# Node work of two graph layers between the edge quads, with balanced column halves and full-height table matmuls

## The chip, the core and the metric

The kernel runs on one core of one Trainium2 chip, in float32. The metric is the device time of one execution in microseconds (us), less is better. Engines are named as the profile names them: PE (TensorE, with PEld for its weight loads), DVE (VectorE), ACT (ScalarE), POOL (GpSimd) and SP (SyncE, which issues most DMAs).

## The reference, cut to what matters

Two message-passing layers over the same graph: 6250 nodes with 160 features (64 scalars and 32 vectors of 3) and 200000 edges sorted by destination. Layer 1 has the same form as layer 0 with 8 edge features, 64 hidden units, and an angle per node. Of layer 0:

```python
s0, s1 = _fctp_scalar_attr(x0, x1, z, W_sc0, W_sc1)
h0, h1 = _fctp_scalar_attr(x0, x1, z, W_l1_0, W_l1_1)
h = jax.nn.silu(edge_features @ W_fc1 / np.sqrt(NEF))
w = h @ W_fc2 / np.sqrt(RN)
e0 = h0[edge_src]
e1 = h1[edge_src]
m0a = w0 * e0 * y0
m0b = w3 * jnp.einsum('eui,ei->eu', e1, y1) / np.sqrt(3.0)
m1a = (w1 * e0)[:, :, None] * y1[:, None, :]
m1b = w2[:, :, None] * (e1 * y0[:, :, None])
ns = jax.ops.segment_sum(mid_s, edge_dst, num_segments=N) * inv
nv = jax.ops.segment_sum(mid_v, edge_dst, num_segments=N) * inv
o0, o1 = _fctp_scalar_attr(ns, nv, z, W_l2_0, W_l2_1)
...
x = _layernorm(x + _L0_gnn_ref(...), axis=-1)
x = _layernorm(x + _L1_gnn_ref(...), axis=-1)
```

Layer 1 returns `jnp.cos(angle) * scfeat + jnp.sin(angle) * conv`, with the angle from the summed scalars.

## The kernel before, in words

The program has five stages in a row, with a barrier over all engines between them: setup, edges of layer 0, nodes of layer 0, edges of layer 1, nodes of layer 1.

**Setup.** PE makes the table of transformed node features h0, h1 for layer 0 (tab_pe, with table_mm, L466 and L467: two matmuls a tile of 128 nodes, 50 tiles, 64 and 96 rows high), ACT scales it by z (L493), POOL stores it to HBM in ten stores (L498). DVE works out, for each quad of four edge tiles, the base row of its window of 48 destination rows. SP writes zeros over the whole accumulator in HBM (zero_rows, L435, 1.12 MB each, ten per layer) and loads weights. A flag says whether all quads fit their windows; if not, the slow general path is taken in place of the edge stage.

**Edges.** There are 392 quads a layer. POOL gathers the four tiles' source rows from the table by indirect DMA (L565, one per tile); a gather of quad k+4 waits for the message of quad k, since there are four buffers (edge_pool, wait on s.msg). PE computes the MLP: L593 (fc1, two quads at a time, on two row groups) and L572 (fc2, four matmuls of 192 columns), ACT the silu between them (L638). DVE builds the one-hot times edge attribute (L719) and the products of weights and gathered rows (L693 to L698). PE sums a quad into its window by one-hot matmuls in two column halves of the array, 256 columns in one half and 192 in the other (L612), adds the row carried over from the quad before (L619), ACT evacuates (L661) from one of two accumulator banks, and SP stores the 48 rows to the accumulator in HBM, one quad after the other (L537, L538). Each matmul in float32 shows as two rows in the trace, a transpose as one.

**Nodes.** Ten chunks of five tiles, with two buffers. SP loads the summed rows, x and x transposed. PE transposes the sums (L888) and multiplies: L897 (64 rows high) and L898 (96 rows high) for the self connection, L904 for the sums (four matmuls, the last one 64 rows high). DVE (layer 0, L950) or ACT (layer 1, L967) copies the transposed rows, DVE adds the residual (L1108) or works out the angle's sine and cosine in a chain of small operations (L1072 to L1089, the eight of L1087 among them) and blends (L1092, L1097), ACT squares and takes the root (L979, L991), DVE normalises (L1122). In layer 0 PE then transposes the new x (L927, L928) and makes the table of layer 1 (table_mm again); POOL stores both (L1146, L1147, L498) and copies x (L1142), and SP zeroes the accumulator of layer 1. Each engine's order is written out by hand.

## Time and profile before

| | us |
|---|---|
| median of 3 runs | 4459.38 |
| lowest, highest | 4444.87, 4460.27 |
| the profiled execution | 4439.59 |
| its span, first to last instruction | 4437.4 |

Busy in that span: PE 3940.3 us (89%), PEld 2842.1 (64%), DVE 2550.2 (57%), ACT 982.0 (22%), POOL 3012.2 (68%). Busy time of an engine counts its instructions, also where nothing waits for them. The mean granted TensorE clock is 0.979 of the full one (2.4 GHz). In a timeline row the first number is the start in us from the span's beginning, the second the length; x32 means that 32 instructions are merged, and the brackets hold the idle time before and what ended it.

### The profile page before, as it was taken

What the parts mean: (1) busy time and instruction counts of PE and PEld (TensorE: products, weight loads), DVE (VectorE), ACT (ScalarE), POOL (GpSimd) and SP (SyncE); (2) the same over time, 40 slices, a digit from 0 to 9 for tenths busy, and PEclk for the clock granted to TensorE, in tenths of its full rate; (3) what the DMA queues carried; (4) which work ended last, traced back from release to release, by engine and by line L of the source; (5) the groups of instructions that cost most, each with busy time, mean ns of one, the idle gap of its engine ahead of it and who ended that gap; (6) DMA issues with size and microseconds to landing.
All of it is one profiled execution on the core that took longest, in us unless ns stands there. A gap on an engine that the chain in (4) does not pass through costs nothing.

```text
span 4437.4 us, 120326 instructions
## 1 busy us (share of the span) xinstructions
PE 3940.3 (89%) x38160; PEld 2842.1 (64%) x38160; DVE 2550.2 (57%) x6979; ACT 982.0 (22%) x2681; POOL 3012.2 (68%) x3202
## 2 busy tenths in 40 slices
PE   7988888888888888887989889998998889998988
...
DMA packets 307563, 425.89 MB, mean 96 GB/s; under 512 B 86898, under 2 KB 239318, under 8 KB 307390
## 3 DMA queue, kind: packets, MB, share of 16 engines
...
q8 instruction: 23, 0.38, 0.0%
...
q14 instruction: 22, 0.18, 0.0%
...
## 4 chain that ended last, share of the span: by engine, by line
POOL 54%; issue 31%; PE 11%; DMA 1%; POOLq 1%; DVE 0%; SPq 0%; ACT 0%; DVEq 0%; ACTq 0%
POOL work L565 54%; PE ps L904 3%; PE ps L888 1%; PE ps L467 1%; PE ps L466 1%; PE ps L898 1%; PE ps L897 1%; DMA work<-x_t 1%; PE ps L612 1%; PE ps L572 1%; POOLq L286 0%; DMA work<-table,work 0%; PE ps L593 0%; PE ps L927 0%; POOLq L209 0%
## 5 line engine op out<-in xcount | busy, mean ns | idle before, releaser
L565 POOL DMA_INDIRECT work<-table,work x3136 | 2965.3, 946 | 966.5 <-issue 954.4
L612 PE MATMUL ps<-work 128*48 128x96 f32 (+1 forms) x25088 | 1545.0, 267 | 413.3 <-DVE work L698 404.6
L612 PEld LDWEIGHTS ps<-work 128*48 128x48 f32 x25088 | 1365.6, 124 | 652.1 <-issue 570.2
L572 PEld LDWEIGHTS ps<-w2s,work 100*128 100x128 f32 (+1 forms) x6272 | 1001.0, 189 | 485.0 <-issue 480.1
L572 PE MATMUL ps<-w2s,work 100*128 100x192 f32 (+1 forms) x6272 | 1233.1, 338 | 1.3 <-ACT work L638 1.3
L719 DVE SCALAR_TENSOR_TENSOR work<-ps,dst_win,y_all 128x192 f32<-128x192 f32 x3136 | 1087.6, 408 | 181.2 <-PE ps L572 180.1
L693 DVE TENSOR_TENSOR work<-ps,work 128x256 f32<-128x256 f32 x784 | 332.7, 424 | 1376.4 <-DMA work<-table,work 1375.3
L638 ACT ACTIVATE work<-ps 100x512 f32<-100x512 f32 (+1 forms) x784 | 466.0, 595 | 2187.4 <-PE ps L593 1957.9
L661 ACT ACTIVATE work<-ps 128x256 f32<-128x256 f32 x784 | 296.1, 378 | 803.1 <-PE ps L619 796.2
L619 PE MATMUL ps<-work 112*1 112x256 f32 (+1 forms) x3128 | 464.7, 351 | 0.0
L593 PE MATMUL ps<-attr_sb,w1s 12*100 12x512 f32 (+1 forms) x1568 | 430.5, 625 | 18.7 <-DMA attr_sb<-attr 18.7
L694 DVE TENSOR_TENSOR work<-ps,work 128x384 f32<-128x384 f32 x784 | 428.9, 547 | 0.0
L698 DVE TENSOR_TENSOR work<-ps,work 128x384 f32<-128x384 f32 x784 | 428.4, 546 | 0.0
L696 DVE TENSOR_TENSOR work<-ps,work 128x256 f32<-128x256 f32 x784 | 324.6, 414 | 0.0
L593 PEld LDWEIGHTS ps<-attr_sb,w1s 12*100 12x100 f32 (+1 forms) x1568 | 87.9, 145 | 187.7 <-issue 187.7
L904 PE MATMUL ps<-lin2s,work 128*128 128x161 f32 (+3 forms) x800 | 153.7, 324 | 1.6 <-DVE work L950 0.9
L619 PEld LDWEIGHTS ps<-work 112*1 112x1 f32 x3128 | 72.1, 81 | 105.1 <-issue 4.5
L904 PEld LDWEIGHTS ps<-lin2s,work 128*128 128x128 f32 (+1 forms) x800 | 123.9, 198 | 20.4 <-issue 18.4
L1152 POOL DMA_DIRECT2D out<-work x10 | 8.7, 868 | 178.8 <-DVE work L1122 178.8
L648 ACT ACTIVATE work<-src_all 128x8 int32 (+1 forms) x392 | 81.4, 208 | 143.5 <-DMA work<-table,work 130.4
L1146 POOL DMA_DIRECT2D x_t<-work x10 | 5.7, 574 | 135.7 <-ACT work L1009 135.7
L888 PE MATMUL ps<-ident,work 128*128 128x128 f32 (+1 forms) x400 | 64.0, 294 | 25.4 <-DMA work<-x_t 25.4
(109 smaller groups left out, 920.7 us busy)
## 6 DMA issues: line engine op xcount, KB each, us to landing
work<-table,work POOLq DMA_INDIRECT x3136
...
```

Source lines behind the costliest of these rows:

```text
L565: pool.indirect_dma_start(gath[:, GT * b + k, :], None, table[l], bass.IndirectOffsetOnAxis(ap=src_i[:, b, k:k + 1], axis=0)).then_inc(s.g ...
L572: ins = nc.tensor.matmul(ps_w[b][:, k, 0:WCOL], hid[0:L["hid"], b, k * P:(k + 1) * P], w2s[l][:, :], start=True, stop=True)
L593: nc.tensor.matmul(ps_hid[r][0:L["hid"], :], w1s[l][rows, :], attr[rows, b, :], start=True, stop=True).then_inc(s.fc1, 1)
L612: ins = nc.tensor.matmul(at[a], onehot[:, b, q, a * WIN:(a + 1) * WIN], m[a], start=q == 0 and a % 2 == 0, stop=end and a % 2 == 1, skip_g ...
L619: ins = nc.tensor.matmul(ps_acc[b][h * HALF:h * HALF + 1, 0:cols], carry[0:HALF + WIN, h, j:j + 1], flush[0:HALF + WIN, 1 - b, 0:cols], st ...
L638: return nc.scalar.activation(hid[0:L["hid"], b, :], ps_hid[b][0:L["hid"], :], ACT.Silu, scale=L["fc1_scale"])
L693: v.tensor_tensor(p0[:, :, 0:S0], w[:, :, 0:S0], h0, mult)
L694: v.tensor_tensor(p0[:, :, S0:FEAT].rearrange("p t (i u) -> p t i u", i=3), w[:, :, S0:BLK].unsqueeze(2).to_broadcast([P, QT, 3, V0]), h1, ...
L696: v.tensor_tensor(p1[:, :, 2:5:2, :], w[:, :, BLK:BLK + S0].rearrange("p t (a c) -> p t a c", c=V0), h0.rearrange("p t (a c) -> p t a c", ...
L698: return v.tensor_tensor(p1[:, :, 0:7:3, :], w[:, :, BLK + S0:WCOL].unsqueeze(2).to_broadcast([P, QT, 3, V0]), h1, mult)
L719: v.scalar_tensor_tensor(onehot[:, b, q, :].rearrange("p (a w) -> p a w", a=4), ps_iota[b].unsqueeze(1).to_broadcast([P, 4, WIN]), dst_win ...
L904: ins = nc.tensor.matmul(o[:, at:at + cols], mid_t[0:n_q, k, q * P:(q + 1) * P], lin2s[l][0:n_q, q, :], start=l == 1 and q == 0, stop=q == ...
```

## The change

- The node work has no stage of its own. It is cut into 17 chunks of three tiles (the last has one tile), and each chunk is spread over twelve edge quads: after each quad step j every engine runs its hook(c, j). The first 216 quads have no node work; chunks 0 to 13 lie beside the next 168 quads, the first part of chunk 14 beside the last 7, and the rest comes after the edges (chunks_left). A chunk may start once all edges of its nodes are summed; the device checks this for the given edges together with the windows, and otherwise takes the general path.
- 391 quads are run instead of 392, the last with three tiles; 49 node tiles instead of 50.
- The sums are five matmuls a tile instead of four, with 224 columns in either half. There is one accumulator bank instead of two, so sums(k) starts only after the evacuation of k-1; the free bank (ps_node) serves all node work. The carry matmuls have 48 columns of weights instead of 1, and write all rows of the window.
- The accumulator is not zeroed any more, but for its last 256 rows.
- In layer 1 fc1 writes the hidden units of tiles 0, 1 and 2, 3 to two halves of the partitions, so that silu covers 128 partitions x 256 and fc2 alternates between two row halves.
- The table matmuls take 128 features of a tile at full height with a block-diagonal weight, and the other 32 features of three tiles in one matmul 96 rows high. In the node work the 64 scalars of x are transposed together with the sums, as columns 448 to 511, so that the self connection's scalar part falls in the last full-height matmul.
- All stores and loads of the node work are issued by SP, between its stores of sums: in layer 0 four loads at j=0, two stores at j=2 and one at j=3; in layer 1 four loads and one store (j=4). The copy of x goes from POOL to ACT (keep). In layer 1 ACT copies the results back to ps_node (back) before DVE blends them. POOL issues gathers only.
- In the setup x transposed is loaded whole, in seven DMAs, and the table's stores have four buffers.

```diff
-CH = 5
-NCH = 10
-NT = CH * NCH
...
+NQ = -(-E // (QT * P))
+LAST_TILES = -(-(E - (NQ - 1) * QT * P) // P)
...
+LOW = FEAT + S0
+ACC = 2 * LOW
+PAIR = 7 * V0
+
+CH = 3
+NC = -(-TILES // CH)
+STEPS = 12
+FIRST = 18
+LOOPED = 14
+LEFT = NQ - STEPS * (FIRST + LOOPED)
+KC = 5
+BANK = 7
...
-        ps_acc = [ps[:, 6 + b, 0:LOW] for b in range(2)]
+        ps_acc = ps[:, 6, 0:LOW]
+        ps_node = ps[:, BANK, :]
...
+        def quads(eng, step, hook):
+
+            for j in range(QT):
+                step(0, j)
+            with eng.Fori(1, STEPS // QT * FIRST) as it:
+                for j in range(QT):
+                    step(it, j)
+
+            def steps_of(c, n):
+                for j in range(n):
+                    step((c + FIRST) * (STEPS // QT) + j // QT, j % QT)
+                    hook(c, j)
+            steps_of(0, STEPS)
+            with eng.Fori(1, LOOPED) as c:
+                steps_of(c, STEPS)
+            steps_of(LOOPED, LEFT)
+
+        def chunks_left(hook):
...
+        def table_mm(out, xa, xb, l, n):
+            for i in range(n):
+                nc.tensor.matmul(out[:, i * FEAT:i * FEAT + P], xa[:, i * P:(i + 1) * P], lin1a[l][:, :],
+                                 start=True, stop=True)
+            return nc.tensor.matmul(out[:, 0:n * FEAT].rearrange("p (i f) -> p i f", f=FEAT)[:, :, P:FEAT],
+                                    xb[0:n * V0, :], lin1b[l][0:n * V0, 0:n * V0], start=True, stop=True)
+
...
+        def fc1_mm(l, r, src):
+
+            rows = slice(r * V0, r * V0 + layers[l]["nef"])
+            w = w1s[l][rows, :]
+            if l == 0:
+                return nc.tensor.matmul(ps_hid[r][0:100, :], w, src[rows, :], start=True, stop=True)
+            for h in range(2):
+                ins = nc.tensor.matmul(ps_hid[r][h * HALF:(h + 1) * HALF, 0:2 * P], w,
+                                       src[rows, h * 2 * P:(h + 1) * 2 * P], start=True, stop=True)
+            return ins
+
+        def silu(l, b):
+            rows, cols = ((100, QT * P), (P, 2 * P))[l]
...
+        def fc2_mm(l, b):
+            for q in (0, 1, 2, 3) if l == 0 else (0, 2, 1, 3):
+                rows, at = (slice(0, 100), q) if l == 0 else (slice(q // 2 * HALF, (q // 2 + 1) * HALF), q % 2)
+                ins = nc.tensor.matmul(ps_w[b][:, q, 0:WCOL], hid[rows, b, at * P:(at + 1) * P], w2s[l][rows, :],
...
+            m = prod1[:, b, q, :].rearrange("p (a c) -> p a c", c=V0)
+            return ((0, 0, 0, FEAT, prod0[:, b, q, :]), (2, 1, 0, BLK, m[:, 2:5, :]), (1, 0, FEAT, S0, m[:, 2:5:2, :]),
+                    (3, 1, BLK, BLK, m[:, 2:7:2, :]), (1, 1, 2 * BLK, V0, m[:, 0, :]))
...
+            def sums(it, j):
+
+                k, b = QT * it + j, j % 2
                 first = isinstance(k, int) and k == 0
-                wait(pe, s.evac, k - 1)
+                wait(pe, s.evac, k)
                 pe.wait_ge(s.msg, k + 1)
-                low, up = ps_acc[b][0:WIN, :], ps_acc[b][HALF:HALF + WIN, :]
-                at = (low[:, 0:FEAT], low[:, FEAT:LOW], up[:, 0:BLK], up[:, BLK:UP])
-                for q in range(QT):
-                    m, end = moving(b, q), first and q == QT - 1
-                    for a in (0, 2, 1, 3):
-                        ins = nc.tensor.matmul(at[a], onehot[:, b, q, a * WIN:(a + 1) * WIN], m[a],
-                                               start=q == 0 and a % 2 == 0, stop=end and a % 2 == 1,
-                                               skip_group_check=True)
+                n = tiles_in(it, j)
+                for q in range(n):
+                    end = first and q == n - 1
+                    for a, h, c, w, m in terms(b, q):
+                        ins = nc.tensor.matmul(ps_acc[h * HALF:h * HALF + WIN, c:c + w],
+                                               onehot[:, b, q, a * WIN:(a + 1) * WIN], m,
+                                               start=q == 0 and c == 0, stop=end, skip_group_check=True)
                 if not first:
-                    wait(pe, s.evac, k)
                     pe.wait_ge(s.carry, it + 1)
-                    for h, cols in enumerate((LOW, UP)):
-                        ins = nc.tensor.matmul(ps_acc[b][h * HALF:h * HALF + 1, 0:cols], carry[0:HALF + WIN, h, j:j + 1],
-                                               flush[0:HALF + WIN, 1 - b, 0:cols], start=False, stop=True,
+                    for h in range(2):
+                        ins = nc.tensor.matmul(ps_acc[h * HALF:h * HALF + WIN, :], carry[0:HALF + WIN, h, j, :],
+                                               flush[0:HALF + WIN, 1 - b, :], start=False, stop=True,
                                                skip_group_check=True)
                 ins.then_inc(s.seg, 1)
 
-            fc1(0, 0, 0)
...
+            def hook(c, j):
+                n, n1 = tiles_of(c), tiles_of(c - 1)
+                if j == 0 and n:
+                    loads(c, n)
+                if l == 0 and n1:
+                    if j == 2:
+                        turned_store(c - 1, n1)
+                    elif j == 3:
+                        table_store(c - 1, n1)
+                if l == 1 and n1 and j == 4:
+                    out_store(c - 1, n1)
+            return hook
...
+                    pe.wait_ge(s.mid_in, IN_INC * (c + 1))
+                    wait(pe, s.tab if l == 0 else s.pre, c if l == 0 else CH * c)
+                else:
+                    pe.wait_ge(s.pre if l == 0 else s.lin_o, CH * c + i)
+                for q in range(4):
+                    ins = nc.tensor.transpose(ps_node[:, q * P:(q + 1) * P], mid[:, i, q * P:(q + 1) * P], ident[:, :])
+                ins.then_inc(s.turned, 1)
+
+            def lin(c, i):
+                pe.wait_ge(s.mid_t, CH * c + i + 1)
+                L = layers[l]
+                at, cols = L["at"], L["cols"]
+                nc.tensor.matmul(ps_node[:, 0:FEAT], xt_v[:, i * P:(i + 1) * P], scvs[l][:, :], start=True, stop=False,
+                                 skip_group_check=True)
+                for q in range(3):
+                    nc.tensor.matmul(ps_node[:, at:cols], mid_t[:, q * P:(q + 1) * P], lin2s[l][:, q, :],
+                                     start=False, stop=False, skip_group_check=True)
+                nc.tensor.matmul(ps_node[:, 0:cols], mid_t[:, 3 * P:4 * P], lin3s[l][:, :], start=False, stop=True,
+                                 skip_group_check=True).then_inc(s.lin, 1)
+
+            def xturn(c, n):
+                pe.wait_ge(s.x, c + 1)
+                for i in range(n):
+                    nc.tensor.transpose(ps_node[:, i * P:(i + 1) * P], xn_a[:, i, :], ident[:, :])
+                nc.tensor.transpose(ps_node[0:n * V0, 3 * P:4 * P], xn_f[:, CH * P:CH * P + n * V0], ident[:, :]).then_inc(s.xturn, 1)
+
+            def rows(c, n):
+                pe.wait_ge(s.xt, c + 1)
+                table_mm(ps_node, nx_a, nx_b, 1, n).then_inc(s.tab_mm, 1)
+
+            def hook(c, j):
+                n, n1 = tiles_of(c), tiles_of(c - 1)
+                if j < 2:
+                    if l == 0 and n1:
+                        (xturn, rows)[j](c - 1, n1)
+                elif (j - 2) // 2 < n:
+                    (turn, lin)[j % 2](c, (j - 2) // 2)
+            return hook
...
+            def hook(c, j):
+                n, n1 = tiles_of(c), tiles_of(c - 1)
+                if j in (2, 4, 6) and (j - 2) // 2 < n:
+                    mid_copy(c, (j - 2) // 2)
+                if l == 0:
+                    if n1 and j < 2:
+                        (xt_copy, tab_copy)[j](c - 1, n1)
+                    if n and j == 9:
+                        stats(c, n)
+                    elif n and j == 11:
+                        keep(c, n)
+                else:
+                    if j in (3, 5, 7) and (j - 3) // 2 < n:
+                        evac(c, (j - 3) // 2)
+                    if j >= 9 and j - 9 < n:
+                        back(c, j - 9, n)
+                    if n1 and j == 1:
+                        stats(c - 1, n1)
+            return hook
...
+            def blend(c, i):
+                link, count = links(c, SINES + i)
+                dve.wait_ge(s.back, CH * c + i + 1)
+                if i == 0:
+                    wait(dve, s.root, c)
+                link(v.scalar_tensor_tensor(pre[:, i, :], ps_node[:, 0:FEAT], st[:, 14, i:i + 1], x_row(c, i), mult, add))
+                v.scalar_tensor_tensor(pre[:, i, :], ps_node[:, FEAT:2 * FEAT], st[:, 13, i:i + 1], pre[:, i, :],
+                                       mult, add, accum_out=st[:, 0, i:i + 1]).then_inc(s.pre, 1)
+
+            def hook(c, j):
+                n, n1 = tiles_of(c), tiles_of(c - 1)
                 if l == 0:
+                    if j in (4, 6, 8) and (j - 4) // 2 < n:
+                        residual(c, (j - 4) // 2)
+                    if n and j == 8:
+                        mean(c, n)
+                    elif n and j == 10:
+                        finish(c, n)
                 else:
...
+                    if n and j == 9:
+                        turns_of(c, n)
+                    elif j in (10, 11) and j - 10 < n:
+                        blend(c, j - 10)
+                    if n1 and j == 0:
+                        if n1 > 2:
+                            blend(c - 1, 2)
+                        mean(c - 1, n1)
+                    elif n1 and j == 2:
+                        finish(c - 1, n1)
+            return hook
+
...
+        def layers_program(eng, edge, general, node, end=lambda eng, l: None):
 
             phase_barrier(eng)
             outside = eng.value_load(flag_i[0:1, 0:1], min_val=0, max_val=1)
             for l in range(2):
                 with eng.If(outside == 0):
-                    edge(eng, l)
+                    edge(eng, l, node(eng, l)) if node else edge(eng, l)
+                    end(eng, l)
                 with eng.Else():
                     general(eng, l)
-                phase_barrier(eng)
-                node(eng, l)
+                    general_barrier(eng, l)
+                    if node:
+                        chunks_all(eng, node(eng, l))
+                    end(eng, l)
```

## Rows read from the trace of the kernel before

**Rows 1.** Windows: stretch, length, busy PE, PEld, DVE, ACT, POOL, then clock.

```profile
0.00:88.30 88.30, 66.40 (x204) 50.49 (x204) 19.41 (x54) 21.60 (x54) 9.42 (x16) 1.00 0.85 290
88.30:2061.90 1973.60, 1752.30 (x18028) 1259.71 (x18028) 1187.24 (x3136) 413.47 (x1077) 1482.62 (x1568) 1.00 0.35 87
2061.90:2284.90 223.00, 200.20 (x1100) 150.53 (x1100) 70.10 (x220) 66.15 (x262) 28.88 (x40) 0.89 0.54 177
2284.90:4260.20 1975.30, 1771.59 (x18028) 1266.94 (x18028) 1189.43 (x3139) 408.77 (x1079) 1482.64 (x1568) 0.98 0.34 86
4260.20:4437.40 177.20, 149.79 (x800) 114.39 (x800) 84.01 (x430) 72.05 (x211) 8.68 (x10) 0.86 0.35 112
```

**Rows 2.** Chain of waits of the page, by engine.

```profile
POOL 54%; issue 31%; PE 11%; DMA 1%; POOLq 1%; DVE 0%; SPq 0%; ACT 0%; DVEq 0%; ACTq 0%
```

**Rows 3.** Timeline, POOL, gathers: first and last of each layer (start us, us).

```profile
88.34 1.02 POOL L565 DMA_INDIRECT work<-table,work  x1 [5.49 <-ACT work L648]
...
2047.33 0.95 POOL L565 DMA_INDIRECT work<-table,work  x1 [0.32 <-issue]
...
2285.96 1.02 POOL L565 DMA_INDIRECT work<-table,work  x1 [6.31 <-ACT work L648]
...
4245.08 0.95 POOL L565 DMA_INDIRECT work<-table,work  x1 [0.30 <-issue]
```

**Rows 4.** Groups by shape, 500 to 1500 us, POOL: busy, mean ns | idle before.

```profile
L565 POOL DMA_INDIRECT work<-table,work x801 | 757.4, 946 | 244.0 <-issue 244.0
```

**Rows 5.** Timeline, PE, one quad with L593 (start us, us).

```profile
1001.74 1.92 PE L612 MATMUL ps<-work 128*48 128x160 f32 x32 [1.10 <-DVE work L698]
1003.59 0.59 PE L619 MATMUL ps<-work 112*1 112x256 f32 x4
1004.11 1.10 PE L593 MATMUL ps<-attr_sb,w1s 12*100 12x512 f32 x4
1005.15 1.57 PE L572 MATMUL ps<-w2s,work 100*128 100x192 f32 x8
1006.77 1.92 PE L612 MATMUL ps<-work 128*48 128x160 f32 x32
```

**Rows 6.** Timeline, PE, a node tile of layer 0 at full clock.

```profile
2212.42 0.60 PE L888 MATMUL ps<-ident,work 128*128 128x128 f32 x4
2212.95 0.54 PE L897 MATMUL ps<-scs,work 64*128 64x160 f32 x2
...
2213.80 1.45 PE L904 MATMUL ps<-lin2s,work 128*128 128x160 f32 x8
```

**Rows 7.** Groups by shape, 4300 to 4420 us, nodes of layer 1.

```profile
L967 ACT ACTIVATE work<-ps 128x512 f32<-128x512 f32 x42 | 24.7, 588 | 0.6
...
L1097 DVE SCALAR_TENSOR_TENSOR work<-work 128x160 f32<-128x160 f32 x43 | 13.9, 383 | 0.3
...
L1087 DVE SCALAR_TENSOR_TENSOR work<-work 128x10 f32<-128x10 f32 x64 | 10.9, 170 | 2.2
...
L991 ACT ACT_TABLE_LOAD x1 | 1.3, 1283 | 0.0
```

**Rows 8.** Timeline of the setup: table matmuls, and the last store.

```profile
60.05 0.69 PE L466 MATMUL ps<-lin1s,work 64*128 64x64 f32 x2
...
61.34 0.69 PE L466 MATMUL ps<-lin1s,work 64*128 64x64 f32 x2
...
81.97 0.87 POOL L498 DMA_DIRECT2D table<-work  x1 [5.77 <-ACT work L493]
```

**Rows 9.** Timeline, PE, L904 of a node tile at the low clock.

```profile
2082.32 1.81 PE L904 MATMUL ps<-lin2s,work 128*128 128x160 f32 x6
```

**Rows 10.** Timeline, nodes of layer 0: normalising on VectorE, stores on POOL.

```profile
2238.06 1.46 DVE L1122 TENSOR_SCALAR work<-work 128x160 f32<-128x160 f32 x5
2238.84 0.56 POOL L1146 DMA_DIRECT2D x_t<-work  x1 [15.39 <-ACT work L1009]
2239.46 0.55 POOL L1147 DMA_DIRECT2D x_t<-work  x1
```

1033 lines of the change are left out of this document (464 added, 569 removed).

## The prediction

> **What bounds the kernel now.** I read the stages first: what each stretch of the span costs and which engine fills it. The windows by stage [rows 1] cut the span into setup (88.3 us), the edges of layer 0 (1973.6), the nodes of layer 0 (223.0), the edges of layer 1 (1975.3) and the nodes of layer 1 (177.2). In both edge stages PE has the largest busy figure (1752 and 1772 us), so a reader of shares would call it PE-bound. The chain of waits says otherwise [rows 2]: POOL work 54% and "issue" 31%, PE 11%. The gathers settle it. The first and last of a layer start at 88.34 and 2047.33, and at 2285.96 and 4245.08 [rows 3]; 1568 gathers in 1959.0 and 1959.1 us are 1.250 us each, and their group shows 0.946 us of work and 0.305 us of issue, with nothing else ahead of any of them [rows 4]. POOL never waits in an edge stage. So an edge quad (four gathers) costs 5.00 us whatever PE does, while PE does it in less.
>
> How much less decides this case. On PE [rows 5] a quad with the first layer of the MLP (L593) takes 1001.74 to 1006.77: sums 1.85, carry 0.52, L593 1.04, L572 1.57 with its small gaps to 1.62; 5.03 in all. Without L593 the same steps make 3.94. The mean is 4.48 of 5.00: 0.52 us free per quad, 6.2 us in twelve.
>
> In the node stages the gathers stand still and POOL has 29 and 9 us of work [rows 1]. These 400.2 us are what the change goes for.
>
> **The change, part by part.**
>
> *Five tiles fewer.* 391 quads with three tiles in the last are 1563 gathers a layer instead of 1568: 5 x 1.25 x 2 = 12.5 us off.
>
> *PE in an edge quad.* The two column halves run side by side: 32 rows carry 4 x 448 columns twice in 1.85 us, where the 8 rows of L572 with 192 columns take 1.57, about 1.02 ns a column, which would make 3.66 us in series; the wider half alone (2048) gives 2.09. So the wide half (256 columns) sets it. Balanced to 224: 1.85 x 224/256 = 1.62, carry 0.46. The price of a fifth matmul per tile isn't in any row. Lower bound: nothing. Upper bound: time goes by number, 1.85 x 20/16 = 2.31. I take 1.62, since rows of 160 and 96 columns differ in their pace now. Layer 0: 4.48 - 0.29 = 4.19 us a quad (upper end 4.88). In layer 1 L572 is split over two row halves. L593 already has two row groups, and 4 rows of 512 columns finish in 1.04 us, half of what they take in series, so row halves do overlap: 1.57 to about 0.8, L593 to between 0.55 and 1.04. A quad of layer 1 is then about 3.2 us (3.9 if the halves don't overlap).
>
> *PE in a chunk.* A node tile at full clock is 0.53 us of transposes, 0.47 for L897 (its neighbour L898 takes the same form; one of the two stays) and 1.45 for L904 [rows 6]: 2.45, times three 7.35. In layer 0 come four more transposes (0.53) and four table matmuls (0.9): 8.8 us. Twelve quads and a chunk are 12 x 4.19 + 8.8 = 59.1 us against POOL's 60.0. Layer 1: 12 x 3.2 + 8.3 (the wider last matmul) = 46.7. So layer 1 has air, and layer 0 just fits, within the error of my prices: by the upper end it would be 67.4, 7.4 us over, 104 us in 14 chunks. A gather of quad k+4 waits only for the message of quad k, so POOL tolerates a delay of some 10 us; a stall that PE makes up within a few quads costs nothing. I add 15 us for layer 0 and 5 for layer 1.
>
> *The other queues.* VectorE is busy 3.0 us in a quad; a chunk adds three residuals or six blends at 0.38, three to six normalising operations at 0.29 [rows 10], and in layer 1 the chain of 22 small links at 0.17 and a gap (4.2 us in one piece) [rows 7]: 8 us at most of the 24 free, delays inside the 10. ScalarE gets copies of 0.59, squares, and two table loads of 1.28 a chunk (Sqrt and back to Silu) [rows 7]; its evacuation must now be done before the next sums, since there is one accumulator bank, but L572 (1.57 us) stands between, which covers a copy of 0.59 and the evacuation. In layer 1 that cover shrinks to 0.8, and up to 0.5 us of PE's air goes at each of nine hooks: not seen. SP gets four loads and up to three stores a chunk between two stores of sums; the stores have one quad of slack in the double-buffered flush. POOL loses its stores and its copy of x to SP and ScalarE.
>
> *Setup.* The table loop is PE's: two matmuls per tile, 1.29 us a tile (60.05 to 61.34) [rows 8], by its pace the low clock, though the record says 1.00 there [rows 1], and 50 tiles with waits for loads last until the store at 81.97. The first gather comes 6.4 us behind that. New: six rows of 128 columns at about 0.22 (L904 at the low clock does six rows of 160 columns in 1.81 [rows 9], so 0.24 at 128 columns and somewhat less without its tail) and the 96-high one at 0.67, 2.0 us for three tiles, 33 us in all; zeroing of 11.2 MB is gone, so that the weights come earlier. Last store near 43, first gather near 49: 39 us off (20 to 50, the latter if the higher load brings the full clock).
>
> *Tails.* What is left after the last quad is chunk 14's end, chunk 15 and one tile of chunk 16, serial through one bank and at the low clock, since PE idles between steps (the clock of the node stages is 0.89 and 0.86 [rows 1]). Cold, a tile costs 0.9 transposes + 0.59 copy + 3.2 matmuls + 0.4 residual + 0.5 for hand-overs = 5.6. Layer 0: 11 until chunk 15 is loaded (in parallel with chunk 14's end), 17 for its tiles, 11 for statistics, turning back and table, 10 for chunk 16, 7 for store and barrier: 56 instead of 223, so 167 off. Layer 1: 14 for chunk 14, 31 for chunk 15 (with 4.2 of links and 5.7 of blends), 16 for chunk 16 and 7 to the end: 68 instead of 177, 109 off.
>
> *Sum.* 4437.4 - 12.5 - 39 - 167 - 109 + 20 = 4130 of span; the execution's own time is 2.2 above its span, so 4132. The profiled execution (4439.6) lies 20 us below the median of the three runs (4459.4) and 5 below the lowest; I add about half of that: **4140 us** as median, 7.2% below.
>
> **The rivals.**
>
> *PE sets the pace in layer 0's looped chunks.* For: 59.1 against 60.0 leaves no room for the drains when PE goes from 128 to 96 rows and back, or for a wait on the single node bank. Against: the slack of 10 us and the row pace above. 3 to 7 us a chunk, 42 to 98 in all: 4180 to 4240.
>
> *Slower: the clock in layer 1.* Layer 1's edges already have a granted clock of 0.98, layer 0's 1.00 [rows 1], with nearly the same busy time. The change leaves PE idle for a third of layer 1. If the clock then stays at 1.2 GHz, a quad is 6.4 us of PE instead of 5.0 and a chunk with its quads 93 instead of 60: 223 x 1.4 + 14 x 33 = 774 us, 4910. It decides from 42% of layer 1's quads on, where it eats the 320 us gained. Against: at the low clock PE is full again, and full PE ran at 1.00 in layer 0. The Trainium skill (TensorE: Matmul & The Clock Gate, What's actually happening) has the clock follow how busy PE was of late; by it the clock would come back, and the time stays at 4140.
>
> *The change doesn't do what it says.* The schedule is checked on the device, and a failed check takes the general path, with four serial scatters a quad (each a landing of over 2 us: 8 us more for 391 quads twice, over 10,000 us). Worked out from the reference's inputs, the bases stand at least 226 rows beyond each chunk's due row, step by 34 at most, and a quad spans 35 rows of the 48: it holds.
>
> **How the numbers follow.** Forecast 0.57, PE-bound layer 0 0.24, VectorE against POOL 0.08, tails or setup shorter by over 30 us 0.06, clock 0.04, general path 0.01. The range of 8 in 10 takes in the forecast with its bounds and PE's case: 4095 to 4240. A measurement of this kernel tells 0.5% (22 us) from no change; all cases but the last two are far beyond: faster 0.94, same 0.01, slower 0.05.
>
> **What would show it.** Right: first gather near 49 us; the gathers of a layer 1954 us from first to last, still 1.25 each with "issue" alone ahead; the sums at 1.6 us a quad with 40 rows in place of 32; from the last gather of layer 0 to the first of layer 1 about 72 us. PE-bound: waits of gathers on VectorE's messages in layer 0 from quad 216 on, PE without idle time there. Wrong: gather durations over 0.95 beside VectorE's links; a clock far below 0.98 in layer 1; sums of 2.3 us; tails over 100 us.

## The result, and the profile after

| | before | after |
|---|---|---|
| median, us | 4458.62 (4 runs) | 4082.68 (4 runs, 4078.90 to 4084.62) |
| the profiled execution | 4439.59 | 4084.62 |
| its span | 4437.4 | 4082.7 |

The changed kernel is faster: ratio 0.9162, 95% interval 0.9143 to 0.9181. The forecast was 4140 us with a range of 4095 to 4240; the time lies 12 us below the low end.

The windows of the changed kernel show where the 355 us of span went (columns as in [rows 1], then DMA share and GB/s). The stretches are setup, 216 quads of layer 0, its 14 chunks, its end, and the same for layer 1:

```profile
0.00:53.30 53.30, 24.39 (x136) 21.86 (x136) 20.85 (x65) 17.61 (x53) 13.50 (x23) 0.81 0.88 284
53.30:1143.30 1090.00, 936.75 (x11727) 715.36 (x11728) 659.11 (x1741) 224.17 (x599) 824.38 (x873) 0.99 0.32 88
1143.30:1983.30 840.00, 815.74 (x9798) 644.15 (x9796) 545.83 (x1539) 264.88 (x723) 635.27 (x672) 0.99 0.42 114
1983.30:2068.00 84.70, 57.84 (x469) 46.08 (x464) 24.68 (x83) 22.18 (x66) 17.94 (x19) 0.72 0.27 76
2068.00:3158.00 1090.00, 822.59 (x12152) 634.95 (x12154) 653.43 (x1742) 175.07 (x599) 824.17 (x873) 0.92 0.32 86
3158.00:3998.00 840.00, 723.27 (x9997) 556.26 (x9995) 594.49 (x1829) 228.55 (x705) 635.41 (x672) 0.92 0.39 106
3998.00:4082.70 84.70, 45.20 (x428) 33.50 (x424) 36.23 (x147) 23.16 (x62) 17.94 (x19) 0.75 0.22 64
```

POOL's busy time is the thing to see: 824 us in each first stretch and 635 in each chunk stretch, the same share of its time with and without node work. The gathers (timeline of POOL; they answer to [rows 3]) give the rest:

```profile
53.33 1.02 POOL L613 DMA_INDIRECT work<-table,work  x1 [5.30 <-ACT work L711]
...
2006.04 0.94 POOL L613 DMA_INDIRECT work<-table,work  x1 [0.30 <-issue]
2068.20 0.94 POOL L613 DMA_INDIRECT work<-table,work  x1 [61.21 <-ACT work L711]
...
4020.60 0.94 POOL L613 DMA_INDIRECT work<-table,work  x1 [0.30 <-issue]
```

1563 gathers in 1952.7 us and in 1952.4: 1.250 each, as before. The group of all of them answers to [rows 4]:

```profile
L613 POOL DMA_INDIRECT work<-table,work x3126 | 2955.1, 945 | 1018.4 <-issue 932.1 <-ACT work L711 79.0 <-DVE work L764 7.3
```

61.2 and 5.3 us of the 79 behind L711 are the two stage starts; what is left is the usual 0.3 us put down to another cause. So no gather was late. Saved are 35.0 us in the setup (88.34 to 53.33), 176.4 between the layers (238.6 to 62.2), 130.2 at the end (192.3 to 62.1) and 13.0 by five gathers fewer a layer: 354.6 of 354.7.

PE's quad in layer 0 (timeline; answers to [rows 5]) and in layer 1:

```profile
606.36 1.72 PE L680 MATMUL ps<-work 128*48 128x160 f32 x37 [1.29 <-DVE work L764]
607.90 0.35 PE L686 MATMUL ps<-work 112*48 112x224 f32 x1
607.91 0.32 PE L680 MATMUL ps<-work 128*48 128x96 f32 x3
608.07 0.56 PE L686 MATMUL ps<-work 112*48 112x224 f32 x3
608.55 1.10 PE L627 MATMUL ps<-attr_sb,w1s 12*100 12x512 f32 x4
609.59 1.57 PE L641 MATMUL ps<-w2s,work 100*128 100x192 f32 x8
...
2601.18 1.72 PE L680 MATMUL ps<-work 128*48 128x160 f32 x37 [1.97 <-DVE work L764]
...
2603.38 0.66 PE L629 MATMUL ps<-attr_sb,w1s 8*64 8x256 f32 x8
2603.97 0.92 PE L641 MATMUL ps<-w2s,work 64*128 64x192 f32 x8
```

The sums are 40 rows now (37 and 3). Sums and carry (L686) last 606.36 to 608.55, 2.19 us; before they were 2.37 (1001.74 to 1004.11 in [rows 5]). In layer 1 the row halves cut L593's 1.04 to 0.59 and L572's 1.57 to 0.92.

In layer 0's chunks PE is all but full. Its waits there, of 840 us (line waited for: us in total, times, longest), and those in layer 1's chunks:

```profile
PE ps L680 <- DVE work L764: 20.3, 21, 3.3
PE ps L974 <- DMA work<-x_t: 3.9, 7, 1.3
...
PE ps L680 <- DVE work L764: 105.4, 62, 4.1
PE ps L974 <- DMA work<-x1b_t: 8.5, 6, 2.0
```

24 us in 14 chunks leave it 1.7 us of 60; layer 1 leaves 8.

### The profile page after: what moved, and what is told of

It is laid out like the page before. It is cut to its first block, busy times and chain, and to the rows that moved or that the text cites. A ratio compares the mean times of both kernels' runs of the same rounds, so it can differ in the third digit from the quotient of the medians.

```text
span 4082.7 us, 132241 instructions
## 1 busy us (share of the span) xinstructions
PE 3425.8 (84%) x44688; PEld 2652.2 (65%) x44688; DVE 2534.6 (62%) x7140; ACT 955.6 (23%) x2805; POOL 2968.6 (73%) x3149
## 4 chain that ended last, share of the span: by engine, by line
POOL 42%; issue 26%; PE 21%; DMA 4%; DVE 4%; ACT 1%; POOLq 1%; ACTq 0%; DVEq 0%; SPq 0%
POOL work L613 42%; PE ps L680 8%; PE ps L641 4%; DMA work<-table,work 3%; PE ps L686 2%; PE ps L984 2%; PE ps L974 1%; PE ps L627 1%; PE ps L981 1%; PE ps L986 1%; DVE work L764 1%; DVE work L760 1%; DMA table<-work 1%; PE ps L629 1%; DVE work L785 1%
## 5 line engine op out<-in xcount | busy, mean ns | idle before, releaser
L680 PE MATMUL ps<-work 128*48 128x96 f32 (+3 forms) x31260 | 1570.1, 255 | 552.8 <-DVE work L764 543.5
L641 PE MATMUL ps<-w2s,work 100*128 100x192 f32 (+1 forms) x6256 | 983.5, 349 | 1.1 <-ACT work L635 1.1
L641 PEld LDWEIGHTS ps<-w2s,work 100*128 100x128 f32 (+1 forms) x6256 | 756.4, 192 | 349.7 <-issue 346.0
L759 DVE TENSOR_TENSOR work<-ps,work 128x256 f32<-128x256 f32 (+1 forms) x782 | 329.7, 422 | 979.2 <-DMA work<-table,work 978.6
L724 ACT ACTIVATE work<-ps 128x224 f32<-128x224 f32 x782 | 278.7, 356 | 2045.1 <-PE ps L686 1979.2
L686 PE MATMUL ps<-work 112*48 112x224 f32 x3120 | 581.8, 373 | 0.0
L764 DVE TENSOR_TENSOR work<-ps,work 128x384 f32<-128x384 f32 (+1 forms) x782 | 428.6, 548 | 0.0
L760 DVE TENSOR_TENSOR work<-ps,work 128x384 f32<-128x384 f32 (+1 forms) x782 | 428.3, 548 | 0.0
L762 DVE TENSOR_TENSOR work<-ps,work 128x256 f32<-128x256 f32 (+1 forms) x782 | 324.6, 415 | 0.0
L686 PEld LDWEIGHTS ps<-work 112*48 112x48 f32 x3120 | 281.8, 131 | 0.0
L627 PE MATMUL ps<-attr_sb,w1s 12*100 12x512 f32 x782 | 218.3, 633 | 11.5 <-DMA attr_sb<-attr 11.5
L629 PE MATMUL ps<-attr_sb,w1s 8*64 8x256 f32 x1564 | 133.6, 411 | 5.8 <-DMA attr_sb<-attr 5.8
L629 PEld LDWEIGHTS ps<-attr_sb,w1s 8*64 8x64 f32 x1564 | 41.5, 134 | 81.8 <-issue 81.8
L711 ACT ACTIVATE work<-src_all 128x8 int32 (+1 forms) x392 | 82.9, 212 | 47.1 <-DMA work<-table,work 31.7
```

What stands on the lines that cost most here:

```text
L627: return nc.tensor.matmul(ps_hid[r][0:100, :], w, src[rows, :], start=True, stop=True)
L641: ins = nc.tensor.matmul(ps_w[b][:, q, 0:WCOL], hid[rows, b, at * P:(at + 1) * P], w2s[l][rows, :], start=True, stop=True)
L680: ins = nc.tensor.matmul(ps_acc[h * HALF:h * HALF + WIN, c:c + w], onehot[:, b, q, a * WIN:(a + 1) * WIN], m, start=q == 0 and c == 0, sto ...
L686: ins = nc.tensor.matmul(ps_acc[h * HALF:h * HALF + WIN, :], carry[0:HALF + WIN, h, j, :], flush[0:HALF + WIN, 1 - b, :], start=False, sto ...
L724: nc.scalar.activation(flush[:, b, :], ps_acc, ACT.Copy).then_inc(s.evac, 1)
L759: v.tensor_tensor(p0[:, :, 0:S0], w[:, :, 0:S0], h0, mult)
```

## The experiments

Each was run beside the kernel before; in brackets stand the ratio to it and its 95% interval. All start from the changed kernel. In the code, c and j are the chunk and the step. "A chunk" is twelve quads with their node work.

**The place.** e1 keeps every form and undoes the placing.

```diff
 def steps_of(c, n):
     for j in range(n):
         step((c + FIRST) * (STEPS // QT) + j // QT, j % QT)
-        hook(c, j)
...
 def chunks_left(hook):
+    chunks_all(None, hook)
```

> The changed kernel with its node work placed behind the edges of each layer instead of between the quads; all else stays. If the gain came from the place: in the tails of the changed kernel a chunk took 24.6 us in layer 0 and 25.2 in layer 1, so 14.4 more of them in series cost 14.4 x 24.6 = 354 and 14.4 x 25.2 = 363 us: about 4800 us, more than the kernel before, whose node stages were 223 and 177 us with two banks and chunks of five. If it came from the form of the node work and the placing hides little that was not short already: within 100 us of the changed kernel's 4083.

4785.34 us (1.0779, 1.0751 to 1.0807). The gathers of a layer took 1953.0 us, and 407.6 and 411.8 us lay behind them. The place alone is worth 703 us, nearly twice the gain: chunks of three tiles through one bank are a slow node stage by themselves (400 us before [rows 1]), which the placing hides.

**How near PE is to its limit.** e2 gives the sums their four matmuls and the wide half back. Its last term is summed in a wrong place, so its output is not the reference's.

```diff
-return (..., (1, 0, FEAT, S0, m[:, 2:5:2, :]), (3, 1, BLK, BLK, m[:, 2:7:2, :]), (1, 1, 2 * BLK, V0, m[:, 0, :]))
+return (..., (1, 0, FEAT, BLK, m[:, 2:7:2, :]), (3, 1, BLK, BLK, m[:, 2:7:2, :]))
```

> The changed kernel with the sums again as four matmuls of 256 and 192 columns (the last term is summed in a wrong place, so the output is not the reference's). If the wider half sets the time of the sums, they and the carry go from 2.20 to 2.4 us or more per quad. The changed kernel's PE waits only 24 us in the 840 us of layer 0's chunks, 1.7 us a chunk; 12 x 0.2 to 0.3 us more leaves it 0.7 to 1.8 us short in each of 14 chunks, so 10 to 25 us less some 10 of slack: 4083 to 4100, the excess in layer 0's chunks alone. If the number of matmuls sets it, the sums get shorter with four in place of five, and the time stays at 4083.

4085.46 us (0.9203, 0.9179 to 0.9227), no difference that can be told. Timeline of PE:

```profile
607.13 1.84 PE L680 MATMUL ps<-work 128*48 128x160 f32 x31 [1.23 <-DVE work L765]
...
609.42 1.10 PE L627 MATMUL ps<-attr_sb,w1s 12*100 12x512 f32 x4
```

Sums and carry last 2.29 us against 2.19: balance and fifth matmul together give 0.10 us a quad, and the 1.2 us a chunk still fit in the 1.7 that were free. The starts of single matmuls in the traces tell the two apart (medians of 180 quads of layer 0): one tile's sums follow the last tile's by 0.437 us before and in e2, and by 0.383 in the changed kernel, 0.88 of it, where 224/256 is 0.875. So the balance gives all of its eighth, 0.22 us in four tiles, and the fifth matmul costs nothing that shows; but from the start of the last row of 160 columns to the end of the carry it is 0.90 us instead of e2's 0.83, which takes a part of it back. e3 goes beyond what is free.

```diff
-nc.tensor.matmul(ps_node[:, 0:FEAT], xt_v[...], scvs[l][:, :], start=True, stop=False, ...)
+for r in range(3):
+    nc.tensor.matmul(ps_node[:, 0:FEAT], xt_v[...], scvs[l][:, :], start=True, stop=False, ...)
+    if r < 2:
+        for q in range(3):
+            nc.tensor.matmul(ps_node[:, at:cols], mid_t[...], lin2s[l][:, q, :], start=False, ...)
```

> The changed kernel with the self connection and three of the four matmuls of the sums (L981, L984) done three times over in every node tile (only the sums of the node features come out otherwise). 2 x (0.37 + 0.82) x 3 = 7.1 us of PE more in a chunk. Layer 0 had 1.7 us free in a chunk, so it would be 5.4 short, 14 x 5.4 = 76 us less some 10 of slack; layer 1 had 60 - 47 and stays. With 2.4 x 4 us (cold twice that) more in either tail: 4083 + 66 + 2 x 15 = about 4180. If PE is not near its limit in layer 0, only the tails: 4115.

4229.84 us (0.9525, 0.9498 to 0.9552). (Each pass starts the sums afresh, so they come out as before after all.) Layer 0 took 71.0 us longer from first to last gather, its chunks 65.1 us each instead of 60.0: 5.1 a chunk, against 5.4 expected. There is no slack to subtract where every chunk is short. The tails grew by 12.2 and 14.7 us. But layer 1 grew by 45.7 us too, where 13 us a chunk should have been free. That was not expected, and e4 led to the reason.

**Layer 1.** e4 undoes the row halves there.

```diff
-        if l == 0: return nc.tensor.matmul(ps_hid[r][0:100, :], w, src[rows, :], ...)
-        for h in range(2): ...
+        return nc.tensor.matmul(ps_hid[r][0:layers[l]["hid"], :], w, src[rows, :], ...)
```

> The changed kernel with fc1 and fc2 of layer 1 as before, on one row half. PE gets 1.57 - 0.92 + 1.04/2 - 0.59/2 = 0.87 us a quad back, layer 1's chunk goes from 723/14 = 51.7 to about 60: if 723 us (at a granted clock of 0.92) is what it needs, it is at the limit and may lose up to 10 us; if the clock goes up with the load, the chunk is 12 x 3.9 + 8.3 = 55 and the time stays at 4083, with a clock nearer to 1.0 in layer 1. If the row halves were what let the node work fit in layer 1: 14 x several us more, above 4120.

4140.03 us (0.9323, 0.9295 to 0.9347): 57 us lost, 52.6 of them in layer 1's gathers. PE was busy 800.75 of 840 us at a granted clock of 0.94, and still 50 us short. One place a chunk tells why. This is one of the two where it cost most (timeline, PE then VectorE):

```profile
3398.35 1.56 PE L636 MATMUL ps<-w2s,work 64*128 64x192 f32 x8
3402.26 3.28 PE L675 MATMUL ps<-work 128*48 128x160 f32 x38 [2.35 <-DVE work L759]
...
3409.24 3.28 PE L675 MATMUL ps<-work 128*48 128x160 f32 x38
...
3418.11 3.28 PE L675 MATMUL ps<-work 128*48 128x160 f32 x38
...
3423.32 1.80 PE L675 MATMUL ps<-work 128*48 128x160 f32 x38
```

```profile
3394.60 0.15 DVE L1132 TENSOR_TENSOR work<-work,z_all 128x3 f32<-128x3 f32 x1
...
3396.79 1.61 DVE L1147 SCALAR_TENSOR_TENSOR work<-work 128x6 f32<-128x6 f32 x8
...
3399.13 1.39 DVE L780 SCALAR_TENSOR_TENSOR work<-ps,dst_win,y_all 128x192 f32<-128x192 f32 x4 [0.34 <-DVE work L1149]
```

VectorE's chain of sine and cosine holds it from 3394.6 to 3399.1 while the next quad's one-hot matrices are due. PE waits 2.35 us, and then three sums in a row last 3.28 us instead of 1.80, at a granted clock of 0.50 where it was 1.00 before the wait. All 14 chunks have this wait (2.0 to 2.4 us), but not this price: behind two of them the clock was low for 20 us, behind three for 10, and behind the other nine for 3 to 7. e12 keeps e4's longer PE work and cuts the chain in two.

```diff
-                    if n and j == 9:
-                        turns_of(c, n)
+                    if n and j in (8, 9):
+                        turns_of(c, n, j - 8)     # links 1 to 9, then 10 to 22
```

> Layer 1 without row halves as in e4 (4140 us), and the chain of 22 links of VectorE cut into two parts, 9 links behind the quad before and the rest where all were. In e4 the chain made PE wait 2.35 us once a chunk (at 3399.9), and the granted clock was 0.50 for 13 to 20 us from there. If that wait and the clock behind it cost e4 its 52 us in layer 1's chunks, they go back to 1.25 us a gather: 4085 to 4095. If PE's load alone (800 busy in 840 us) is too much, it stays at 4140.

4090.03 us (0.9199, 0.9162 to 0.9236): 50 of the 57 us are back, though PE's work is the same. In layer 1's chunks PE's waits for VectorE fell from 32.4 us (in 14, the longest 2.4) to

```profile
PE ps L675 <- DVE work L759: 14.4, 22, 3.6
```

and the granted clock there rose from 0.94 to 0.98. That the wait and the clock behind it were the cost is shown. An estimate of the shares: over layer 1's chunks the clock was low for 116 us in e4 and for 27 in e12, and PE does about half its work in such time (sums in 3.28 us instead of 1.80), so some 44 us of work; its waits for VectorE over all of e4's chunks (34.8 us) fell by 20. The clock is about two thirds. e19 is the same cut in e3 (both diffs above).

> e3 (more PE work in each node tile, 4230 us) with VectorE's chain in two parts. In e3 layer 1 lost 45 us in its chunks with PE busy 735 of 840 us and waiting 84 us for VectorE. If the chain is what makes PE wait and lose its clock, as e12 showed, layer 1 gets 30 to 45 of them back: 4185 to 4200. If it is the load of PE in the node steps themselves: 4230. Layer 0 stays at 71 us over in either case.

4211.08 us (0.9472, 0.9453 to 0.9491), 19 less than e3, where 30 to 45 were expected. Layer 1's gathers took 1971.1 us instead of 1998.1, so the chain was 27 of its 46 us. Here the sum of the waits doesn't explain it, the clock does: PE's waits for VectorE in layer 1's chunks are the same in sum (66.8 us in e3, 68.3 in e19), but the longest fell from 3.9 to 1.9 us, and the granted clock rose from 0.96 to 1.00. The other 19 us are not the clock: in e19's 858 us for 14 chunks PE is busy 766.6, and waits 68.3 for VectorE and 19.7 for loads.

**What POOL's pace hides.** e5 lets POOL go faster, to see the next limit: it leaves out the fourth gather of a quad, whose messages are then made from the rows of an earlier quad, so its output is not the reference's.

```diff
-                for q in range(tiles_in(it, j)):
+                for q in range(QT if isinstance(it, int) and it == 0 else QT - 1):
                     pool.indirect_dma_start(gath[:, QT * j + q, :], None, table[l], ...)
```

> The changed kernel with the fourth gather of a quad left out from quad 4 on (its rows are those of an earlier quad). If POOL's gathers bound the changed kernel, PE sets the pace next: 937/217 = 4.32 us a quad and 58.3 a chunk in layer 0 (223 x 4.32 + 14 x 58.3 = 1780 us), and in layer 1 something between POOL's 3.75 a quad (1466 us) and PE's 812/215 = 3.78 a quad and 51.7 a chunk (1567): 3425 to 3530 in all. If PE or VectorE bounds it already, it stays near 4083.

3566.45 us (one run), 36 us over the expected range: layer 0's gathers took 1756 us (1780 expected), layer 1's 1630 (at most 1567). The windows (216 quads and 14 chunks of layer 0, then of layer 1):

```profile
53.50:958.50 905.00, 903.16 (x11483) 695.91 (x11485) 635.99 (x1706) 208.61 (x588) 614.38 (x650) 0.99 0.34 85
958.50:1775.50 817.00, 810.80 (x9823) 640.04 (x9821) 540.51 (x1534) 260.17 (x712) 477.26 (x505) 1.00 0.38 100
1870.00:2683.00 813.00, 732.57 (x11995) 561.29 (x11996) 649.58 (x1720) 164.13 (x591) 614.63 (x651) 0.99 0.37 93
2683.00:3467.00 784.00, 697.11 (x9951) 534.61 (x9946) 584.75 (x1793) 226.54 (x699) 477.82 (x506) 0.95 0.38 96
```

POOL was the bound of the changed kernel, in both layers. In layer 0 PE is now full: 905/216 = 4.19 us a quad and 817/14 = 58.4 a chunk, the least that its steps take. In layer 1 a quad is 3.76 us, POOL's three gathers, but a chunk 56.0, where PE is busy only 697 of 784: it waits 64 us for VectorE (the longest 3.7, at the chain) and 19 for loads. So a chunk of layer 1 needs 56 us as its steps stand, not the 47 of PE's sum.

**VectorE and the gathers.** e6 adds operations on SBUF alone to each quad.

```diff
+                for r in range(4):
+                    v.tensor_scalar(spare[:, 4 * b + r, :], spare[:, 8, :], -1.0, 2.0, add, mult)
                 dve.wait_ge(s.gathered[j], 16 * QT * it + 16 * n)
```

> The changed kernel with four more tensor_scalar operations of VectorE on 128x160 in SBUF alone in each quad, before its products (the same form as L1114, whose results nobody reads). If such operations hold up the gathers, each of 391 x 2 quads gets some 4 x 0.25 = 1 us longer, about 780 us more, and gathers take over 0.95 us. If not: 1.0 to 1.2 us more of VectorE's 3.0 per quad fits 5.0; gathers stay at 0.946 and 1.25 apart, 4083, or up to 50 more in layer 1's chunks, where VectorE was busy 594 of 840 us and gets 14 us more in 60.

4157.20 us (one run), 75 more, by neither number. Timeline of POOL and of VectorE:

```profile
411.00 0.95 POOL L615 DMA_INDIRECT work<-table,work  x1 [0.30 <-issue]
412.25 1.33 POOL L615 DMA_INDIRECT work<-table,work  x1 [0.30 <-issue]
413.89 0.95 POOL L615 DMA_INDIRECT work<-table,work  x1 [0.30 <-issue]
...
412.77 0.69 DVE L792 TENSOR_SCALAR spare<-spare 128x160 f32<-128x160 f32 x4
```

293 of the 3126 gathers took over 1.0 us, up to 1.50, and together they account for 70 of the 75 us; the mean went from 945 to 969 ns. 1911 gathers met none of these operations and took 0.946 us in the mean; of the 1215 that met some, 289 took over 1.0. The 359 that met more than 0.6 us of them took 1.12 in the mean, 229 of them over 1.0. The added operations are 3128, so each costs 0.02 us on average, not its own 0.25. The Trainium skill (SBUF — State Buffer, Who interferes with whom) has tensor_scalar in a two-port mode shut GpSimd out while it runs; the longer gathers speak for that rule, but a whole instruction's wait is not what most of them show: three in four that met such operations stayed under 1.0. In turn 323 of the added operations took over 0.3 us (the median is 0.236). That only a part of a gather is open to it would fit (of 178 gathers into which the operations came after 0.6 us, one took over 1.0); no run tests it. In the changed kernel L1114 is there too (147 rows of 0.35 us), and 3 gathers in all took over 1.0 us.

**The setup.** e7 puts layer 0's zeroing back, e11 and e17 take the edge attributes y_all out of the way.

```diff
 # e7
+            for ch in range(10):
+                sp.dma_start(acc[0]... [:, 5 * ch:5 * (ch + 1), :], zeros...).then_inc(rows_zeroed, 16)
+            sp.wait_ge(rows_zeroed, 160)
 # e11, e17
-            sp.dma_start(y_all[:, :, :], t["y"]).then_inc(y_loaded, 16)
+            sp.dma_start(y_all[:, 0:QT * QT, :], t["y"][:, 0:QT * QT, :]).then_inc(y_loaded, 16)
 # and the rest of it as the last DMA of the setup (e11), or behind its barrier (e17)
```

> The changed kernel with the zeroing of layer 0's accumulator back in the setup (ten DMAs of 1.12 MB among the loads of weights). If the changed setup is bound by its DMAs (their share is 0.9 to 1.0 from 0 to 40 us, at 281 GB/s over the 53 us), 11.5 MB more at 300 to 400 GB/s take 29 to 38 us: first gather at 82 to 91 instead of 53.3. If the table matmuls set it: within 10 us of 53.

> The changed kernel with y_all (3.1 MB) loaded in two parts: 16 tiles where it was, the rest as SP's last DMA of the setup, awaited by VectorE behind quad 3. If the setup is bound by its DMAs (15.15 MB at 281 GB/s), 3.1 MB less ahead of the last table store are 8 to 11 us: first gather at 43 to 46, 4072 to 4075. If matmuls and copies of the table set it: 53, and 4083.

> e11 with the second part of y_all (2.9 MB) loaded only behind the barrier that ends the setup. If total traffic ahead of the last table store bounds the setup (e11 only moved y_all against the stores: DMA share 0.74 from 40 to 53 us), 2.9 MB less at 281 to 400 GB/s: first gather at 43 to 46 instead of 53.3, 4073 to 4076. If the load lands too late for quad 4 (20 us after the first gather), part of it comes back. If the table's own chain sets it: 4083.

4109.29 (one run), 4083.49 (0.9196, 0.9170 to 0.9223) and 4078.34 us (0.9170, 0.9151 to 0.9189). The last table store and the first gather of e7 and of e17:

```profile
51.74 1.33 POOL L567 DMA_DIRECT2D table<-work  x2 [0.77 <-ACT work L557]
79.85 1.02 POOL L618 DMA_INDIRECT work<-table,work  x1 [26.78 <-ACT work L716]
```

```profile
39.71 2.18 POOL L562 DMA_DIRECT2D table<-work  x3 [0.71 <-ACT work L552]
47.17 1.02 POOL L615 DMA_INDIRECT work<-table,work  x1 [5.28 <-ACT work L713]
```

In e7, a little under the 82 to 91 expected, the table is stored at 53 and the end waits for the zeros: beside the new matmuls the zeroing costs 26.5 us, and without its removal everything else would have saved 8.5 of the 35.0. That does not make the zeroing three quarters of the gain. In the kernel before (timeline of POOL, then of SP) the table came last:

```profile
75.33 0.87 POOL L498 DMA_DIRECT2D table<-work  x1 [5.36 <-ACT work L493]
81.97 0.87 POOL L498 DMA_DIRECT2D table<-work  x1 [5.77 <-ACT work L493]
```

```profile
69.27 4.17 SPq L435 DMA_DIRECT2D acc<-zeros  x3
```

The table's last stores are 6.2 to 6.6 us apart, five tiles at PE's 1.29 (an estimate: with the zeros alone taken out that pace would have stayed). That kernel was not run; by this reading either part holds the setup up without the other, and the 35.0 us need both. In e11 the first gather came at 55.80: the DMA only changed its place among the table stores. In e17 it came 6.2 us earlier, less than 8 to 11, and the two gaps behind the gathers were 2.0 and 2.1 us longer in that profile, so the whole was 4 us, within the intervals.

**The tails.** e9 and e16 keep PE busy there with matmuls that nobody reads, e15 does chunk 14 in half the quads.

```diff
 # e9, e16: behind PE's steps of the tail, 4 or 6 (e9), 3 or 4 (e16)
+                nc.tensor.matmul(ps[:, 4, 0:P], ident[:, :], ident[:, :], start=True, stop=True)
 # e15
+            for j in range(LEFT):
+                step(...)
+                for i in range(2 * j, min(2 * j + 2, STEPS)):
+                    hook(LOOPED, i)
```

> The changed kernel with matmuls of 128x128 that nobody reads between PE's steps after the last quad (4 behind each step of a tile, 6 behind each of the four others). In both tails PE runs at a granted clock of 0.69 to 0.70 by the mean. If low load is what lowers the clock there and its tiles are long for that (5.3 us where turn, copy, matmuls and residual at the full clock make 3.7), each tail gets 5 to 8 us shorter: 4067 to 4073. If the added matmuls only stand in the way, or the copies and hand-overs set the time: 4083 or more.

> e9 with fewer idle matmuls where they stood in the way. In e9 the granted clock of the tails was 1.00, a tile of chunk 15 took 3.67 us instead of 5.3, but 28 idle matmuls (6.4 us) stood behind the last tile of chunk 15 and 44 (10 us) behind that of chunk 16, where the changed kernel's whole chunk end took 8.8. Now 20 (4.6 us) and 16 (3.7 us). If they were what gave the gain back: 5 us less for chunk 15 and 4 for chunk 16 in layer 0, some 5 in layer 1: about 4070. If the loads and stores between the steps set the tails: 4080 to 4083 again.

> The changed kernel with two steps of chunk 14 behind each of the last quads instead of one, so that all twelve are done when the edges end (the chunk starts at quad 384 as before). In the changed kernel chunk 15's first transposes start 23.6 us (layer 0) and 20.6 us (layer 1) behind the last gather. If chunk 14's rest sets that, they start some 14 to 16 us behind it, 6 us less in each layer: about 4071, less up to 5 us where PE is full beside the last quads (layer 0). If the last sums' store and the loads set it: 4083.

e9: 4082.60 us (0.9194, 0.9168 to 0.9221). A tile of chunk 15 in the changed kernel, then in e9 (timeline of PE):

```profile
2029.67 1.09 PE L974 MATMUL ps<-ident,work 128*128 128x128 f32 x4 [1.14 <-ACT work L1052]
2031.44 0.90 PE L981 MATMUL ps<-scvs,work 96*128 96x160 f32 x2 [0.69 <-ACT work L1014]
2032.13 1.81 PE L984 MATMUL ps<-lin2s,work 128*128 128x160 f32 x6
2033.73 0.74 PE L986 MATMUL ps<-lin3s,work 128*128 128x160 f32 x2
2034.96 1.11 PE L974 MATMUL ps<-ident,work 128*128 128x128 f32 x4 [0.49 <-DVE work L1095]
```

```profile
2028.85 0.63 PE L986 MATMUL ps<-ident,work 128*128 128x128 f32 x4 [0.22 <-ACT work L1064]
...
2032.52 0.60 PE L986 MATMUL ps<-ident,work 128*128 128x128 f32 x4
...
2038.92 6.41 PE L653 MATMUL ps<-ident 128*128 128x128 f32 x56
...
2051.57 9.99 PE L653 MATMUL ps<-ident 128*128 128x128 f32 x88
```

5.29 us a tile became 3.67: the low clock (0.69 to 0.70 over a tail, 1.00 in e9) is worth 1.6 us a tile. The gap between the layers was still 61.3 us (62.2 in the changed kernel), for the idle matmuls stood in the way for 6.4 and 10 us. With fewer (e16) 4079.27 us came out (0.9172, 0.9154 to 0.9191), 3 us less where I expected 13, and by the intervals no difference. The gap between the layers was 57.2 us; in the nine profiles of kernels that change nothing in the node work there (the changed kernel's two among them) it is 59.9 to 64.3. The end, 60.3, lies within what those show (58.8 to 66.0). e15 was a miss: 4103.80 us (0.9232, 0.9213 to 0.9251), 21 more. The gathers of the last quads came late (9.8 us in layer 0, 6.6 in layer 1), and the gaps behind them (62.6, 63.6) did not shrink. PE ran behind POOL there: layer 0's last carry matmuls ended at 2031.4, 15 us behind the last gather, instead of 2016.3 and 10, so by this reading what was put ahead of the last sums only delayed them.

**A schedule that the data forbid.** e10 sets chunk 0 twelve quads earlier (FIRST 17, LOOPED 15); e14 is e10 with e11 and the split chain.

> The changed kernel with its chunks one place (twelve quads) earlier: chunk 0 behind quad 204, chunks 0 to 14 done beside the quads, 15 and 16 after them, with what chunk 14 leaves over beside the last seven quads. In the changed kernel chunk 15's first transposes start 23.6 us (layer 0) and 20.6 us (layer 1) behind the last gather, since chunk 14 ends there; with only the last sums and their store ahead of its loads they start some 14 us behind it: 7 to 9 us less in each layer, 4066 to 4070. If the chain from last gather through store and load sets that time: 4083.

> Chunks one place earlier (e10), y_all in two parts (e11) and the chain of VectorE in two parts (e12's, with the row halves kept), all in one. The gains lie in different stretches and should add: 4083 - 16 - 9 = 4058, the chain's part nothing, as no gather waits in layer 1 of the changed kernel. If they don't add (the first gathers then wait for the rest of y_all, or chunk 14 beside the last quads stalls PE): 4065 or more.

43317 and 43319 us. I had worked out the due quads as if the edges were spread evenly over the nodes. In the reference's inputs the destinations crowd at the low rows, and chunks 12 to 14 would then start 38 to 93 rows too early (due row less base row 86, 123 and 141, with 48 allowed), so the device took the general path. Here one sees its price, four scatters a quad one after another.

**The parts that help, together.** e18 is e16, e17 and the split chain; e20 is the changed kernel again, run beside e18.

> The changed kernel with the fewer idle matmuls in the tails (e16), the late second part of y_all (e17) and VectorE's chain in two parts. e16 showed a gap between the layers 5 us shorter and an end 1.7 us shorter, e17 a first gather 6.2 us earlier; they lie apart and should add: 13 us under the changed kernel in the same call, 4070 or so. If part of them was variation between calls: 4074 to 4080.

> The changed kernel itself, as the measure for e18 in the same call: 4083, 0.916 to 0.918 of the kernel before.

e18: 4074.75 us (0.9160, 0.9145 to 0.9174), e20: 4087.04 (0.9191, 0.9177 to 0.9205): 12.3 us or 0.3% less, with intervals that only just don't touch. The profiles differ by 9.7 us: setup 48.05 instead of 53.52, gap 58.3 instead of 60.5, end 62.3 instead of 63.7. It beats the changed kernel, by little; how much of it is the split chain no run shows.

## Why the prediction was right, and where it was wrong

The mechanism was right: POOL's gathers set the pace, node work fits between them, and what is left is setup and tails (e1, e5). What failed is the sum of the tails and the added allowance: the two tails were priced 30 us too high, the stalls 20, and 10 us for the step from span to median weren't there. The setup erred by 4 the other way. Against the span of 4130 (a tail is the whole gap behind the last gather: what it was before, less what was to be saved):

| term | predicted | measured | in the sum |
|---|---|---|---|
| five gathers fewer a layer | -12.5 | -13.0 | -0.5 |
| setup | -39 | -35.0 | +4 |
| last gather to first of layer 1 (238.6 - 167) | 71.6 | 62.2 | -9 |
| last gather to end (192.3 - 109) | 83.3 | 62.1 | -21 |
| stalls | +20 | 0 | -20 |
| from the span to the median | +10 | 0 | -10 |

- **Stalls, +20: the term that was wrong in kind.** I added 15 and 5 us although the sum came out under 60 and the four buffers were named as cover. No gather was late. e2 shows the same with 1.2 us a chunk more, e3 what it takes: 7.1 us more cost 5.1. Within the free margin of 1.7 the stall was zero, and beyond it nearly the whole excess of 5.4; nothing between was tried.
- **Tails, -30: the largest mis-sizing.** Each step was priced high (the wait until chunk 15 holds the 15 to 16 us that the gap before has beyond the node stage: 11 + 16 = 27 in layer 0, 14 + 15 = 29 in layer 1): until chunk 15's first transposes 23.6 us in layer 0 (27 predicted) and 20.6 in layer 1 (29), its tiles in layer 0 15.4 (17) and its end 9.2 (11), chunk 16, store and barrier 13.9 (17); in layer 1 chunk 15 took 25.2 (31), and the rest 16.3 (23). A cold tile was 5.3 as against 5.6; the other terms had no rows behind them but round numbers.
- **The range** took in the rival on the high side and only 35 us on the low side of 4130, where four terms could each be 10 to 20 us too high.
- **PE in a quad of layer 0, 4.19 us:** e5 measures 4.19, by two errors that cancel. Sums and carry together came down by 0.18 (2.37 to 2.19) instead of 0.29: the sums did what was predicted, the carry didn't. And from the start of fc2 to the next sums it is 1.50 us in e5 instead of 1.62 [rows 5], which I had left as it was. A chunk: 59.1 predicted, 58.4 measured.
- **PE in layer 1:** a quad with L629 is 3.7 us and one without 3.1, mean 3.4 against 3.2. The chunk's 46.7 was the wrong measure: e5 shows 56.0, because of the chain and the waits for loads. I wrote that layer 1 "has air", 13 us a chunk; it had 4, and without the row halves, which I priced as a mere gain of PE time, it would have stalled (e4). The chain of VectorE was priced rightly (4.2 in one piece; 4.5) but not followed to PE's wait and from there to its clock.
- **Setup:** I had the zeroing as a side effect. With it left in, the new matmuls and all the rest would have saved 8.5 us, not 39 (e7). And I made the new table loop PE's, 33 us in one piece; PE is busy 24.4 of 53.3 us there, and with 2.9 MB less to load ahead of it the first gather came 6.2 us earlier (e17).
- **Rival, PE in layer 0:** not met, but only by 1.7 us a chunk (e2, e3).
- **Rival, VectorE and POOL:** not met; yet the row I held against it (a store of 0.56 us, [rows 10]) did not exclude it, for e6 shows gathers of up to 1.5 us beside such operations. The changed kernel has 147 of them (L1114) and e6 3128 more, and with the 147 alone nothing shows.
- **Rival, the clock in layer 1:** the granted clock fell from 0.98 to 0.92, with stretches of at most 7 us at the lower level beside its chunks, and no late gather. It came back each time, as the Trainium skill (TensorE: Matmul & The Clock Gate, What's actually happening) has it for a PE that is busy again. Where PE is full (e4) even these stretches cost.
- **General path:** not taken; its price, if it is, is 43,317 us (e10), four times the 10,000 that I had as a floor.
